# Two-layer attention and feed-forward kernel, eight sequences: later x loads moved, quantised rows turned by VectorE, last output stored in four tiles

## The edit

The loads of x for sequences 1 to 7 are issued after the first unit's second operand; those of 2 to 7 wait besides for all scores of the first unit. The rows are quantised in transposed order: VectorE turns the already transposed xn_t in blocks of 32x32 back into rows of 32 elements, quantises, and turns the result again in blocks, so the four TensorE transposes and the copy (quant_t) are gone and two VectorE transposes of 128x512 are new. The last projection goes to four PSUM banks; each tile of 128 columns is added by itself and stored by SyncE with a transfer of its own. The tables of jobs are altered around it. Left out of the diff below are small shifts of jobs in the table LAST, the table lines without a change, and the declarations of the new semaphores.

```diff
-             qk_norm1="dve", w_t="dve", quant_t="dve", quant_mm="dve",
+             qk_norm1="dve", w_t="dve", quant_mm="dve",
...
-     6: [("quant", 0, 2), ("quant", 0, 3), ("quant", 0, 4)], 7: [("quant", 0, 5), ("quant", 0, 6), ("quant_t", 0), ("quant_w", 0)],
-     9: [("take", 0, "A", 0), ("norm0", 1, 0)], 10: [("norm0", 1, 1)], 11: [("w_t", 0), ("regroup", 0, "A", 0)],
-     12: [("bias", 0), ("quant_mm", 0)], 14: [("norm0", 1, 2), ("norm0", 1, 3)], 15: [("norm0", 1, 4), ("x_t0", 1)]},
-    {0: [("q0", 1)], 1: [("take", 0, "A", 1)], 2: [("k0", 1), ("lambda", 0), ("regroup", 0, "A", 1)], 3: [("quant", 1, 0)],
-     4: [("v0", 1), ("quant", 1, 1), ("quant", 1, 2)], 6: [("quant", 1, 3)], 7: [("quant", 1, 4)],
-     9: [("exact0", 1), ("quant", 1, 5), ("take", 0, "B", 0), ("quant", 1, 6)], 10: [("regroup", 0, "B", 0)], 11: [("quant_t", 1)],
+     6: [("quant", 0, 2), ("quant", 0, 3), ("quant", 0, 4)], 7: [("quant", 0, 5)], 9: [("take", 0, "A", 0)],
+     10: [("quant", 0, 6), ("quant_w", 0), ("norm0", 1, 0)], 11: [("w_t", 0), ("regroup", 0, "A", 0)],
+     12: [("norm0", 1, 1), ("bias", 0), ("quant_mm", 0)], 14: [("norm0", 1, 2), ("norm0", 1, 3)], 15: [("norm0", 1, 4), ("x_t0", 1)]},
+    {0: [("q0", 1)], 1: [("take", 0, "A", 1)], 2: [("lambda", 0), ("regroup", 0, "A", 1)], 3: [("quant", 1, 0)],
+     4: [("v0", 1), ("quant", 1, 1), ("quant", 1, 2)], 5: [("k0", 1)], 6: [("quant", 1, 3)], 7: [("quant", 1, 4)],
+     9: [("exact0", 1), ("take", 0, "B", 0)], 10: [("regroup", 0, "B", 0)], 11: [("quant", 1, 5), ("quant", 1, 6)],
...
-     14: [("ff1", 0, 1), ("quant", 2, 4)], 15: [("ff1_b", 0, 1), ("quant", 2, 5), ("quant", 2, 6)]},
-    {1: [("ff1", 0, 2), ("take", 1, "B", 1), ("ff1_b", 0, 2)], 2: [("regroup", 1, "B", 1)],
-     3: [("quant_t", 2), ("bias", 2), ("combine", 1, 0), ("combine", 1, 1), ("combine", 1, 2)], 4: [("quant_mm", 2)],
-     5: [("combine", 1, 3)], 6: [("ff1", 0, 3), ("combine", 1, 4), ("ff1_b", 0, 3)], 7: [("exact0", 2), ("combine", 1, 5)],
-     8: [("v0", 2)], 9: [("take", 0, "C", 0), ("out_t0", 1)], 10: [("regroup", 0, "C", 0), ("project0", 1), ("norm1", 1, 0)],
+     14: [("ff1", 0, 1), ("quant", 2, 4)], 15: [("quant", 2, 5), ("quant", 2, 6)]},
+    {0: [("ff1_b", 0, 1)], 1: [("ff1", 0, 2), ("take", 1, "B", 1), ("ff1_b", 0, 2)], 2: [("regroup", 1, "B", 1)],
+     3: [("bias", 2), ("combine", 1, 0), ("combine", 1, 1), ("combine", 1, 2)], 4: [("quant_mm", 2)], 5: [("combine", 1, 3)],
+     6: [("ff1", 0, 3), ("combine", 1, 4), ("ff1_b", 0, 3)], 7: [("exact0", 2), ("combine", 1, 5)], 8: [("v0", 2)],
+     9: [("take", 0, "C", 0), ("out_t0", 1)], 10: [("regroup", 0, "C", 0), ("project0", 1), ("norm1", 1, 0)],
...
-     5: [("quant", 1, 2), ("quant", 1, 3)], 6: [("ff1", -1, 3), ("quant", 1, 4)], 7: [("ff1_b", -1, 3)], 8: [("k0", 1)],
-     9: [("take", 0, "B", 0), ("quant", 1, 5)], 10: [("quant", 1, 6)], 11: [("regroup", 0, "B", 0), ("quant_t", 1)],
+     5: [("quant", 1, 2), ("quant", 1, 3)], 6: [("ff1", -1, 3), ("quant", 1, 4)], 7: [("ff1_b", -1, 3)],
+     9: [("take", 0, "B", 0), ("k0", 1), ("quant", 1, 5)], 10: [("quant", 1, 6)], 11: [("regroup", 0, "B", 0)],
      12: [("bias", 1), ("quant_mm", 1)], 14: [("exact0", 1), ("ff2", -1)], 15: [("ff2_b", -1)]},
-    {1: [("take", 0, "B", 1), ("ff_t", -1)], 2: [("regroup", 0, "B", 1)], 3: [("combine", 0, 0)], 4: [("v0", 1), ("combine", 0, 1)],
-     5: [("combine", 0, 2), ("combine", 0, 3)], 7: [("combine", 0, 4), ("combine", 0, 5)], 8: [("out_t0", 0)],
+    {1: [("take", 0, "B", 1)], 2: [("regroup", 0, "B", 1)], 3: [("combine", 0, 0)], 4: [("v0", 1), ("combine", 0, 1)],
+     5: [("combine", 0, 2), ("combine", 0, 3)], 6: [("ff_t", -1)], 7: [("combine", 0, 4), ("combine", 0, 5)], 8: [("out_t0", 0)],
...
+LAST_JOB = EPILOGUE[-1]
...
-        QUANT_OPS = 13
-        QUANT_AT = (0, 3, 4, 6, 8, 10, 12, 13)
+
+        QUANT_OPS, QUANT_W_OPS = 15, 13
+        QUANT_AT = (0, 4, 5, 7, 9, 11, 13, 15)
...
+            for t in range(T):
+                sp.wait_ge(last_added, t + 1)
+                sp.dma_start(out[NSEQ - 1].rearrange("(p t) d -> p t d", t=T)[:, t], x_all[:, NSEQ - 1, t]).then_inc(last_stored, 16)
+            sp.wait_ge(last_stored, 16 * T)
...
-            for b in range(1, NSEQ):
-                pool.dma_start(x_all[:, b], x_dram[b].rearrange("p (t d) -> p t d", t=T)).then_inc(x_loaded, 16)
             write(pool, 0, 0, 1, [0], first_written[1])
             load(pool, unit("A", 0), 1)
+
+            for b in range(1, NSEQ):
+                if b == 2:
+                    pool.wait_ge(scores_made, 2 * STEPS)
+                pool.dma_start(x_all[:, b], x_dram[b].rearrange("p (t d) -> p t d", t=T)).then_inc(x_loaded if b > 1 else x1_loaded, 16)
 
...
+                if b == NSEQ - 1:
+                    return
...
-                    pe.wait_ge(quant_ops, 2 * QUANT_OPS)
+                    pe.wait_ge(quant_w_ops, QUANT_W_OPS)
...
-                elif name == "quant_t":
-                    pe.wait_ge(quant_ops, (b + 2 if b else 1) * QUANT_OPS)
-                    ins = transposes(ps, lambda t: quant[:, t * P:(t + 1) * P])
                 elif name == "quant_mm":
-                    after("quant_t", b)
+                    pe.wait_ge(quant_ops, (b + 1) * QUANT_OPS)
                     after("w_t", 0)
                     for t in range(T):
                         ins = in_columns(ps[:, t * P:(t + 1) * P], quant_t[:, t * P:(t + 1) * P], wf_t[:])
                 elif name in ("project0", "project1"):
                     pe.wait_ge(out_made[layer], b + 1)
                     for t in range(T):
-                        ins = in_columns(ps[:, t * P:(t + 1) * P], out_t[:, t * P:(t + 1) * P], (wp0 if layer == 0 else wp1)[:])
+
+                        dst = ps_s[:, t, 0:P] if item == LAST_JOB else ps[:, t * P:(t + 1) * P]
+                        ins = in_columns(dst, out_t[:, t * P:(t + 1) * P], (wp0 if layer == 0 else wp1)[:])
+                        if item == LAST_JOB:
+                            ins.then_inc(last_made, 1)
+                    if item == LAST_JOB:
+                        return
...
-                        dve.wait_ge(x_loaded, 16 * (NSEQ - 1))
+                        dve.wait_ge(x1_loaded, 16)
+                    elif (layer, b) == (0, 2):
+                        dve.wait_ge(x_loaded, 16 * (NSEQ - 2))
...
-            def quantise(occ, x, F, part):
-
-                base = occ * QUANT_OPS
+            def quantise(b, part):
+
+                ops, base, F = (quant_ops, b * QUANT_OPS, N) if b is not None else (quant_w_ops, 0, D)
                 nb = F // BLOCK
                 amax, sc, r = (q_blk[:, i, 0:nb] for i in range(3))
                 xs, p2, t = (tmp[:, i, 0:F] for i in range(3))
+                x = quant[:] if b is not None else wf_raw
                 blk = lambda a: a.rearrange("p (b e) -> p b e", e=BLOCK)
-                done = [QUANT_AT[part]]
+                done = [QUANT_AT[part] if b is not None else 0]
                 settled()
 
                 def step(ins):
-                    ins.then_inc(quant_ops, 1)
+                    ins.then_inc(ops, 1)
                     done[0] += 1
-                    last[:] = quant_ops, base + done[0]
+                    last[:] = ops, base + done[0]
                     dve.wait_ge(*last)
-                if part == 0:
+                if part == 0 and b is not None:
+                    wait_taken(dve, ("x_t0", b))
+                    if b == 0:
+                        dve.wait_ge(first_half, 1)
+                        dve.wait_ge(w0_summed, 1)
+                    step(nc.vector.transpose(x, xn_t[:]))
+                if part in (0, None):
                     step(nc.vector.tensor_reduce(amax, blk(x), AX.X, ALU.max, apply_absolute_value=True))
                     step(nc.vector.tensor_scalar(sc, amax, 1.0 / FP6_MAX, SCALE_EPS, ALU.mult, ALU.max))
                     step(nc.vector.reciprocal(r, sc))
-                elif part == 1:
+                if part in (1, None):
                     step(nc.vector.tensor_tensor(blk(xs), blk(x), rows(r, BLOCK), ALU.mult))
-                elif part == 2:
+                if part in (2, None):
                     step(nc.vector.tensor_scalar(p2.bitcast(I32), xs.bitcast(I32), 0x7F800000, None, ALU.bitwise_and))
                     step(nc.vector.tensor_scalar(p2, p2, 1.0, None, ALU.max))
-                elif part == 3:
+                if part in (3, None):
                     step(nc.vector.scalar_tensor_tensor(t, p2, 1.5 * 2.0 ** 20, xs, ALU.mult, ALU.add))
                     step(nc.vector.scalar_tensor_tensor(t, p2, -1.5 * 2.0 ** 20, t, ALU.mult, ALU.add))
-                elif part == 4:
+                if part in (4, None):
                     step(nc.vector.tensor_tensor(xs, t, xs, ALU.subtract))
                     step(nc.vector.scalar_tensor_tensor(xs, p2, 1.0 / 16, xs, ALU.mult, ALU.is_le))
-                elif part == 5:
+                if part in (5, None):
```

(37 more changed lines are left out.)

## The computation

```python
def _mx_quantize(t, eps=1e-30):          # used on x2 and on the weight
    blocks = t.reshape(rows, K // 32, 32)
    scales = jnp.maximum(jnp.max(jnp.abs(blocks), axis=-1) / 7.5, eps)
    q = _nearest_on_grid(blocks / scales[..., None], _GRID)
    return (q, scales)

xn = _layernorm(x, axis=-1)
x = x + _L0_attn_ref(xn, ...) + _L0_ffn_ref(xn, weight, bias)   # ffn: dequantised xn @ dequantised W.T + bias
xn = _layernorm(x, axis=-1)
x = x + _L1_attn_ref(xn, w_qkv, w_proj) + _L1_ffn_ref(xn, k0, k1, k2, s0, s1, s2)
```

## Baseline

| what | before |
|---|---|
| time, median of 3 (lowest to highest) | 874.63 us (871.47 to 875.64) |
| profiled execution: time, span | 872.51 us, 870.7 us |
| busy share of the span: TensorE, ScalarE, VectorE, GpSimd | 93%, 88%, 63%, 4% |
| granted TensorE clock over the span | 0.98 |
| TensorE's longest wait for the transposes of the first quantised rows | 4.7 us |
| from issue to landing: x of sequence 0 (256 KB, queue of SyncE) | 2.7 us |
| from issue to landing: an output (256 KB, queue of GpSimd, median) | 6.8 us |

### Its profile

The page is one execution under the profiler, slowest core; times in us unless marked ns, Lnnn a source line. Parts: engine busy times, 40 slices in busy tenths (PEclk is TensorE's granted clock), DMA queues, the critical chain, the costliest instruction groups (busy, mean ns, idle before and its releaser), DMA issues.

```text
span 870.7 us, 17841 instructions
## 1 busy us (share of the span) xinstructions
PE 808.3 (93%) x6767; PEld 287.7 (33%) x6767; DVE 545.4 (63%) x1205; ACT 765.2 (88%) x856; POOL 36.0 (4%) x57
## 2 busy tenths in 40 slices
PE   6688898999999989999999999999998999999995
PEld 4122222342333323333233323333242323333342
DVE  6667478676774666746775567756677476476321
ACT  3679997889889998999889998999988999889984
POOL 5000000000000000000000000000000000000000
PEclk9889998999999999999999999999999999999998
DMA  6807315630728015460527407281164704205100
GB/s 182 170 9 149 52 50 148 146 49 8 209 49 142 11 69 142 104 99 1 148 62 142 59 1 209 50 138 16 49 162 100 102 17 133 52 1 167 43 13 13
DMA packets 41618, 75.52 MB, mean 87 GB/s; under 512 B 5872, under 2 KB 7024, under 8 KB 41520
## 3 DMA queue, kind: packets, MB, share of 16 engines
q1 hardware_dynamic: 39612, 68.45, 36.1%
q0 software_dynamic: 1824, 5.70, 2.1%
q10 hardware_dynamic: 92, 0.16, 0.1%
HBM read 36.84 MB, written 35.65 MB: 83 GB/s over the span
## 4 chain that ended last, share of the span: by engine, by line
PE 72%; ACT 11%; DVE 9%; issue 5%; DMA 1%; DVEq 0%; SPq 0%; ACTq 0%; POOL 0%; POOLq 0%
PE ps_pv L877 31%; PE ps_s L858 20%; ACT probs L707 11%; PE ps_misc L728 7%; PE ps_misc L732 7%; PE ps_misc L733 5%; PE ps_misc L721 2%; DMA q_ab<-shift 1%; DVE pv_sb L1308 1%; DVE v_aug L1167 1%; DVE tmp L1159 0%; DVE h_lo L1106 0%; DVE tmp L1158 0%; PE ps_misc L779 0%; ACT ff_out L657 0%
## 5 line engine op out<-in xcount | busy, mean ns | idle before, releaser
L707 ACT ACTIVATE probs<-ps_s 128x1024 f32<-128x1024 f32 x768 | 726.5, 1046 | 61.8 <-PE ps_s L858 60.5
L877 PE MATMUL ps_pv<-probs,v_aug 128*32 128x512 f32 x3072 | 413.5, 610 | 10.2 <-ACT probs L707 5.8
L858 PE MATMUL ps_s<-q_ab,k_ab 18*128 18x512 f32 (+1 forms) x1088 | 143.5, 500 | 28.8 <-ACT probs L707 20.3
L858 PEld LDWEIGHTS ps_s<-q_ab,k_ab 18*128 18x128 f32 (+1 forms) x1088 | 54.7, 184 | 197.7 <-ACT probs L707 153.7
L877 PEld LDWEIGHTS ps_pv<-probs,v_aug 128*32 128x32 f32 x3072 | 61.9, 108 | 118.5 <-issue 81.2
L732 PE MATMUL ps_misc<-h_hi,k_w 128*128 128x512 f32 x192 | 85.7, 446 | 2.7 <-DVE v_aug L1167 1.2
L858 PE MATMUL ps_s<-q_c,k_c 34*128 34x512 f32 x448 | 84.8, 453 | 0.0
L1104 DVE CAST h_hi<-ff_out 128x512 fp32r<-128x512 f32 x64 | 27.4, 428 | 89.0 <-ACT ff_out L657 87.5
L1308 DVE STREAM_TRANSPOSE pv_sb<-ps_pv 128x512 f32<-128x512 f32 x48 | 34.4, 717 | 70.8 <-PE ps_pv L877 67.5
L733 PE MATMUL ps_misc<-h_lo,k_w 128*128 128x512 f32 x192 | 75.9, 395 | 0.0
L732 PEld LDWEIGHTS ps_misc<-h_hi,k_w 128*128 128x128 f32 x192 | 35.9, 187 | 88.4 <-issue 48.8
(11 more groups left out here) (164 smaller groups left out, 563.1 us busy)
## 6 DMA issues: line engine op xcount, KB each, us to landing
parts_dram<-qk_parts SPq DMA_DIRECT2D x32, 512.0 KB, 3.7
parts_dram<-qk_parts SPq DMA_DIRECT2D x62, 256.0 KB, 4.1
q_ab<-parts_dram SPq DMA_DIRECT2D x60, 128.0 KB, 4.6
k_ab<-parts_dram SPq DMA_DIRECT2D x60, 128.0 KB, 5.9
q_c<-parts_dram SPq DMA_DIRECT2D x14, 512.0 KB, 7.5
k_c<-parts_dram SPq DMA_DIRECT2D x14, 512.0 KB, 8.8
out_dram<-x_all POOLq DMA_DIRECT2D x8, 256.0 KB, 6.8
x_all<-in_L_attn_x_dram POOLq DMA_DIRECT2D x7, 256.0 KB, 6.1
```

The source lines that it names most:

```text
L707: nc.scalar.activation(probs[:, U.slot(s), 2 * half:2 * half + 2], ps_s[:, 2 * pair:2 * pair + 2], ACT.Exp, scale=SCALE[U.layer]).then_inc ...
L858: ins = nc.tensor.matmul(ps_s[:, bank, :], k[row:row + n, slot, c * P:(c + 1) * P], q[row:row + n, slot, :], start=True, stop=True)
L877: ins = nc.tensor.matmul(ps_pv[32 * j:32 * j + 32, :], v_aug[:, U.v, c, a:a + 32], probs[:, U.slot(s), j, :], start=c == 0 and not odd, st ...
```

## A guess before measuring

Bounds: shift rows' landing at the head, VectorE's chain further into the first unit, TensorE's work in the steady part. Gains of 3.5, 3.5, 2.5 and 2.5 us sum to 12 us off 874.6: 862.6 us, range 857 to 868.

## Timing with the edit

The edit saved 1.5% of the run time.

The changed kernel took 859.48 us (median of 4, 858.98 to 861.05) beside 873.86 us for the kernel before: ratio 0.9848, 95% interval 0.9825 to 0.9872, faster by 1.5%. In a second measurement it took 858.08 us (5 runs) beside 872.64 us, ratio 0.9835 (0.9821 to 0.9850). The profiled spans are 857.8 and 870.7 us, 12.9 us apart.

The account below looks back on a forecast made before the run.

Parts of the forecast that it names:

- The head: First scores waiting for shift rows: landing falls from 6.69 us to about 3 us with x loads behind; 3.5 us gained.
- The first unit: VectorE's quantising chain: two 0.7 us turns replace 1.8 us and two handovers, weight's transpose comes earlier; 3.5 us gained.
- The steady units: Later sequences, TensorE-bound: seven times 0.59 us of transposes removed, 4.1 us, cut to 2.5 us where ScalarE's exponentials limit.
- The forecast fear: Each sequence: late turns and moved jobs hold the shared PSUM bank, losing 2 us each, 879 us; chance of slower 0.03.
- The end: Last add's start to span's end: quarter adds under matmuls and SyncE's store cut 6.2 us to 3.7; 2.5 us gained.

## Looking back

### Why the prediction was right, and which of its terms were not

The forecast was 862.6 us, 857 to 868, from four terms that sum to 12 us; the kernel took 859.48 us beside 873.86, and 858.08 beside 872.64 in a second measurement. The largest cause of the gain, 4.5 of the 12.9 us between the profiled spans, is that seven loads of x no longer stand ahead of the rows that the first scores need: these rows land in 2.2 us instead of 6.7, and with those loads alone put back the first scores and every take up to the 37th were 4.7 us late. (A take is VectorE's copy of the finished values out of PSUM, two in each unit, 48 in all.) The next is the last store, issued by SyncE instead of GpSimd: 3.1 us.

**The head: 3.5 us forecast, 4.5 us seen.** The reading was right: the first scores waited for a small transfer of SyncE's while 1.8 MB of x, not needed for 30 us or more, moved on the same DMA engines. The landing was set at about 3 us, by the one load at the start of the kernel (2.7 us for 256 KB); it was 2.2 us. The Trainium skill, "DMA: Bandwidth & Descriptors", section "Issuing engines are not separate DMA queues", says that transfers started by different engines run on the same 16 DMA engines and interleave. The traces agree: the loads were GpSimd's and the rows SyncE's, and the rows took 6.7 and 6.9 us to land with the loads ahead of them and 2.2 us without.

**The first unit: 3.5 us forecast, 1.4 us seen by the second take, 2.0 us by the sixth.** This step failed in its size. The prediction said that two turns on VectorE in place of four transposes and a copy would free the first unit, and took the shift of the weight's transpose for the gain. That transpose did come earlier, by 8.0 us (46.49 instead of 54.48), 3.5 us of it beyond the head's gain. But VectorE's chain, from the copy of the first values out of the shared bank to the last quantising of the weight, took 23.9 us before and after: the copy (0.70 us) and the wait for the transposes went, and the two turns (1.44 us) and the take that now stands inside it (0.73 us) came in their place. So it still held TensorE, for 2.9 us where it had been 4.7 at the rows. After that wait eight matmuls took 1.76 us instead of 1.00, at a granted clock of 0.73 from 45 to 50 us; the kernel before had 0.50 there, so the low clock is no new loss of the change. Moving a take ahead of the wait only moved the wait. With the old quantising and tables and all else as changed, the second take came 2.8 us later. The size is rough: in four traces with the same instructions up to the second take it lies between 59.5 and 61.3 us, so that the 1.4 us could be 0.7 to 2.6.

**The steady units: 2.5 us forecast, 2.5 us seen, in part by luck.** The step held in its direction: TensorE is the bound there and VectorE, busy two thirds of the time, has room for the turns. When four transposes for each sequence were given back to TensorE as mere work, without a copy or a wait, the kernel fell back by 0.7 us for each of the seven later sequences, and by 3.1 us in all between the sixth take and the last. The prediction priced them at 0.59 us each, 4.1 us, and cut this to 2.5 us for the places where ScalarE limits. No such discount shows: each step was paid in full, and what lowered the sum was 0.9 us less waiting for shift rows near 665 us and 0.3 us near the seventh take. The change itself gained only 0.4 us for each sequence between the 12th and the 36th take, so about 0.3 us of each 0.7 was lost again to something that was not separated (the turns and the moved jobs came with it). That the sum still came out at 2.5 us is luck: the discount was given for another reason. The work taken off TensorE is thus enough to explain the gain, and the handover through the shared bank is not needed for it. The forecast fear, that the turns and the moved jobs would hold the bank and cost 2 us for each sequence, did not come true: TensorE's busy share of the steady stretch stayed at 95%.

**The end: 2.5 us forecast, 3.8 us seen, and its cause only half named.** The forecast was counted from the start of the last add, the 3.8 us from the last take. The prediction put the gain on quarter adds under the matmuls and on SyncE's store together. With one whole add and one store by SyncE the end was 7.2 us from the last take, beside 6.8 with the four tiles and 9.8 with one whole add and GpSimd's store. From the end of the add to the end of the span a store took 5.5 us by GpSimd and 2.4 us by SyncE, so the queue gave 3.1 us. The tiles gave between nothing and 0.7 us, by an estimate for the two clocks of the last matmuls. SyncE needs 1.79 us to issue four stores, against 0.36 us for one, and that uses up most of what the smaller adds save. The clock decides which part shows. The last 32 matmuls took 1.93 us in the kernel before and 1.08 us in the first profile of the changed one, but 1.93 us again in its second, so this is no property of the change. With slow matmuls on both sides the end went from 10.6 to 6.9 us, 3.7 us less; with fast ones, old end against new in the kernel that is otherwise the changed one, from 9.8 to 6.8, 3.0 us less. Slow matmuls cost the old end 0.8 us and the new one 0.1. The Trainium skill, "DMA: Bandwidth & Descriptors", section "Specifications", gives a first-byte latency of about 1 us for transfers issued by GpSimd and about 0.6 us for SyncE's, by which an estimate of the difference would be 0.4 us. Over the whole way from the end of the add to the end of the span it is 3.1 us here, and the measurement decides.

**What stays open.** The spans of the profiles differ by 12.9 us, the medians by 14.4 and 14.6. What can differ besides is the granted clock: 0.976 to 0.983 in nineteen executions of the kernel before, 0.983 to 0.990 in nine of the changed kernel. In the second measurement the means are 0.979 and 0.988. An estimate from these: a mean clock lower by 0.010 over an 870 us span is 17 us more at the lower level (1.2 instead of 2.4 GHz), and half of that, 9 us, would be lost if TensorE bounded all of it. Some of that is already inside the terms above. Whether the remainder is a lasting effect of shorter waits was not separated. The kernels with the loads, the old end or the four transposes put back had medians 2.6 to 4.5 us further from the changed kernel than their spans were; with the old quantising it was the other way, 7.8 us by the median and 11.7 by the span. The clock may be the reason, which no run shows. The three medians for loads, quantising and end sum to 20.9 us (16.7 if counted from the first measurement of the changed kernel), more than the whole gain. The sizes above are therefore read from the traces, the directions from the times.

### What to carry to other kernels

Look for the first wait that nothing can hide, and ask what else is on the DMA engines while it lasts: late data issued early by another engine costs there at full price, and moving it costs nothing if its reader comes tens of microseconds later. Where one engine is over 95% busy and another has a third free, as here, price the work that leaves the busy engine at its full duration, and expect the move itself to take some of it back: here 0.7 us for a sequence against 0.4 gained. A job moved ahead in a queue only pays if the wait behind it does not reappear at the next consumer. For the last store of a kernel, which nothing overlaps, change the queue first and split the tile second.

### What the runs showed of the hardware

The same output of 256 KB ended the kernel 5.5 us after its data was ready when GpSimd stored it and 2.4 us after when SyncE did. Of the 3.1 us, 0.6 lie before the issue begins (0.59 against 0.03), 0.2 in the issue (0.54 against 0.36), and 2.3 between the end of the issue and the end of the span (4.4 against 2.0). Executions of one kernel scatter with the granted clock of TensorE: with the old end put back, 860.85 us at 0.989 and 868.23 us at 0.981. The estimate by the method above is 0.008 x 866 = 6.9 us, the difference 7.4. And with the same instructions the clock came out differently between executions at the same place: the first two score groups behind the wait for the shift rows took 0.67 and 0.80 us in the changed kernel (clock 0.50 from 20 to 25 us), and 0.51 us each (clock 1.00) in the kernel with the added transposes, which differs from it only from 46.7 us on and was 1.1 us ahead at the second take. Without any difference in the instructions up to there, the second take lies between 59.5 and 61.3 us in four traces, so one trace does not size a gain of 1 or 2 us there.
